# A segment sum over 206,250 edges: 312 sorted groups and 678 raw tiles in place of 324 and 642

**Trace summary.** The page is one execution under the profiler, slowest core; times in us unless marked ns, Lnnn a source line. Parts: engine busy times, 40 slices in busy tenths (PEclk is TensorE's granted clock), DMA queues, the critical chain, the costliest instruction groups (busy, mean ns, idle before and its releaser), DMA issues.

```text
span 1694.1 us, 49821 instructions
## 1 busy us (share of the span) xinstructions
PE 1491.6 (88%) x16835; PEld 1361.5 (80%) x16835; DVE 1307.0 (77%) x3571; ACT 799.1 (47%) x2250; POOL 1041.1 (61%) x1014
## 2 busy tenths in 40 slices
PE   7368889879899889889979979989887999979997
PEld 3157778778789889789979979979886888869996
DVE  8499577697787688688779768768665888858887
ACT  7536568667457457547646656645452000000005
POOL 1223557767777777767777777777777777750000
PEclk9569999999999999999999999999998999989998
DMA  9673456667778788878878878878887999968882
GB/s 320 230 234 105 145 163 207 200 194 252 241 239 281 242 259 273 258 226 271 274 243 270 275 243 262 275 247 258 258 255 221 311 315 313 320 199 229 229 232 84
DMA packets 348014, 408.92 MB, mean 241 GB/s; under 512 B 30099, under 2 KB 237074, under 8 KB 347634
## 3 DMA queue, kind: packets, MB, share of 16 engines
q1 hardware_dynamic: 278966, 259.49, 52.4%
q0 software_dynamic: 48144, 133.61, 21.6%
q10 hardware_dynamic: 20652, 12.64, 2.6%
HBM read 252.47 MB, written 153.16 MB: 239 GB/s over the span
## 4 chain that ended last, share of the span: by engine, by line
PE 46%; POOL 21%; issue 10%; ACT 8%; DVE 8%; DMA 5%; DVEq 1%; SPq 0%; POOLq 0%; ACTq 0%
POOL bounce L548 17%; PE p_sort L1266 8%; PE p_sort L1268 8%; PE p_sort L1245 8%; PE p_sort L1264 7%; PE p_raw L1245 5%; DMA bounce<-rows,row_at 4%; PE p_y L1245 4%; POOL bounce L558 4%; ACT arena L631 2%; ACT pool_w L604 2%; PE p_last L1264 2%; PE p_rank L1209 2%; ACT rows L666 2%; DVE place L1011 1%
## 5 line engine op out<-in xcount | busy, mean ns | idle before, releaser
L548 POOL DMA_INDIRECT bounce<-raw,raw_at x642 | 676.3, 1053 | 195.7 <-issue 195.1
L1268 PE MATMUL p_sort<-byte,place 128*128 128x128 bf16 x3888 | 699.4, 222 | 0.0
L1266 PE MATMUL p_sort<-byte,place 128*128 128x128 bf16 x3888 | 699.3, 221 | 0.0
L1264 PE MATMUL p_sort<-data,place 128*128 128x129 bf16 x2907 | 530.2, 226 | 35.2 <-DVE byte L1004 32.1
L1019 DVE TENSOR_TENSOR onehot<-node_iota,blk 128x596 f32<-128x596 f32 x526 | 408.7, 777 | 145.6 <-PE p_y L1245 65.0
L558 POOL DMA_INDIRECT bounce<-rows,row_at x324 | 340.9, 1052 | 200.6 <-ACT rows L666 127.6
L1266 PEld LDWEIGHTS p_sort<-byte,place 128*128 128x128 bf16 x3888 | 387.3, 100 | 7.6 <-issue 0.3
L1268 PEld LDWEIGHTS p_sort<-byte,place 128*128 128x128 bf16 x3888 | 381.4, 98 | 0.0
L1245 PE MATMUL p_sort<-onehot,blk 128*128 128x149 f32 x2304 | 338.9, 300 | 30.1 <-DVE onehot L1019 26.4
L1245 PEld LDWEIGHTS p_sort<-onehot,blk 128*128 128x128 f32 x2304 | 310.0, 192 | 59.0 <-issue 34.5
L664 ACT CAST rows<-p_last 128x129 bf16<-128x129 f32 x324 | 99.6, 307 | 483.7 <-PE p_sort L1268 356.2
(11 more groups left out here) (216 smaller groups left out, 1315.8 us busy)
## 6 DMA issues: line engine op xcount, KB each, us to landing
blk<-bounce SPq DMA_DIRECT2D x526, 258.0 KB
data<-in_edge_attr_dram SPq DMA_DIRECT2D x161, 384.0 KB
raw<-in_edge_attr_dram SPq DMA_DIRECT2D x83, 384.0 KB
bounce<-zeros SPq DMA_DIRECT2D x5, 2064.0 KB, 18.7
bounce<-raw,raw_at POOLq DMA_INDIRECT x642
raw<-in_edge_attr_dram ACTq DMA_DIRECT2D x24, 384.0 KB
bounce<-zeros SPq DMA_DIRECT2D x22, 258.0 KB, 5.8
bounce<-zeros POOLq DMA_DIRECT2D x21, 258.0 KB, 6.2
```

What stands on the lines that cost most here:

```text
L548: pool.indirect_dma_start(out=bounce_e[:, :], out_offset=bass.IndirectOffsetOnAxis(ap=raw_at[:, n:n + 1], axis=0), in_=raw[:, n // T % RGR ...
L1264: nc.tensor.matmul(upper(g, k), lhsT=lhsT, rhs=tile[:, t, :].bitcast(bf16)[:, 1::2], start=(t == 0), stop=(t == T - 1))
L1266: nc.tensor.matmul(lower(g, k), lhsT=lhsT, rhs=byte1[:, g % SORTS, t, :], start=(t == 0), stop=False)
L1268: last = nc.tensor.matmul(lower(g, k), lhsT=lhsT, rhs=byte0[:, g % SORTS, t, :], start=False, stop=(t == T - 1))
```

**Starting point.**

| | us |
|---|---|
| time, median of 3 runs (1688.35 to 1697.63) | 1695.25 |
| profiled execution: time | 1695.73 |
| profiled execution: span of the instructions | 1694.1 |
| TensorE busy, 16,835 matmuls | 1491.6 (88%) |
| VectorE busy | 1307.0 (77%) |
| ScalarE busy | 799.1 (47%) |
| GpSimd busy | 1041.1 (61%) |
| raw stores, L548, 642 at a mean of 1053 ns | 676.3 |
| stores of sorted rows, L558, 324 at a mean of 1052 ns | 340.9 |

**Reference program.**

```python
# x: 6250 x 128, src: 206250 indices, edge_attr: 206250 x 128, all float32 / int32
agg = segment_sum(edge_attr, src, num_segments=6250)      # one row for each node
h   = concatenate([x, agg], axis=1) @ W1 + b1             # 256 wide
y   = h @ W2 + b2                                         # 128 wide
out = layernorm(x + y)                                    # over the 128 features
```

**Change tried.** Twelve groups more are left raw: 312 sorted groups (`Y`) and 678 raw tiles (`TILES`). Part A is 510 raw tiles instead of 492, part B 168 instead of 150. From group 86 on, 1.8 raw tiles instead of 1.7 are stored with each group. By the formulas of the kernel, `BLOCKS` becomes 523 and `EARLY` 226, and the last segment of blocks, which needs all tiles, has 125 blocks instead of 120; when the loop ends, 188 raw tiles are left instead of 154.

```diff
-    Y = 324
+    Y = 312
 ...
-    PARTS = ((0, 492), (492, TILES))
-    PIECES = ((0, 0, 156), (0, 156, 492), (1, 492, TILES))
+    PARTS = ((0, 510), (510, TILES))
+    PIECES = ((0, 0, 156), (0, 156, 510), (1, 510, TILES))
 ...
     def tiles_after(g):
         slow, fast = max(0, min(g, BLOCK_FROM) - RAW_FROM + 1), max(0, g - BLOCK_FROM)
-        return min((12 * slow + 17 * fast) // 10, TILES)
+        return min((12 * slow + 18 * fast) // 10, TILES)
```

**Outcome.** New time over old: 1.0171, so slower.

| | before | after |
|---|---|---|
| time, median, us | 1696.44 (4 runs, 1688.35 to 1700.88) | 1725.01 (4 runs, 1720.81 to 1727.43) |
| profiled execution: time / span, us | 1695.73 / 1694.1 | 1722.82 / 1721.1 |

The ratio of after to before is 1.0171, with a 95% interval of 1.0126 to 1.0217: the kernel is slower by 28.6 us (the difference of the medians).

What follows compares the result with a forecast made beforehand. The prediction took GpSimd's row of indirect stores, issued one after the other, as the bound. 1695 us plus 32 for 24 more issues, minus 8 for waits, plus 6 for blocks gave 1725 us, range 1710 to 1737.

Steps and rivals of the forecast that it cites:

- The stores bound the woven loop, not TensorE, which is busy for 93% there: From 500 to 1290 us GpSimd's indirect stores issue one after the other, waiting only 19.8 us for rows; other engines wait.
- The pace follows the count and not the bytes: GpSimd's stores, row block or raw tile, each take about 1.33 us, so smaller raw stores help nothing.
- 24 more issues at 1.33 us, plus 32 us: GpSimd's row of stores loses 12 of sorted rows and gains 36 raw ones: plus 32 us.
- The loop's waits for rows shrink, minus 8 us: In the woven loop, more stores for each group take back part of GpSimd's 19.8 us of waits: minus 8 us.
- 188 raw tiles wait behind the loop instead of 154, and the loop ends only 13 us earlier: The loop ends 13 us earlier, but more raw tiles remain, and blocks behind the second part need the last one landed.
- Five more blocks behind the last store, plus 6 us: Behind the last store 125 blocks are summed instead of 120; 13 take 15.0 us there, so plus 6 us.
- TensorE's longer wait costs nothing of its own: TensorE waits longer ahead of the blocks behind the last store; this was put at nothing.
- At the best, all of GpSimd's waits go, with about 10 us of them before 500 us, and it ends at 1703 us: Strongest way to end not slower: GpSimd's loop waits for rows vanish, 32 us shrink to 2, giving 1703 us, not below.

**Why the prediction came out right.**

The main cause of the loss is that the kernel runs at the pace of GpSimd's indirect stores, one after the other, and the change makes them 990 instead of 966. Adding 24 such stores to the kernel before, and nothing else, took it from 1695.8 to 1722.4 us, 26.6 us more, where the change had measured 28.6 (1696.4 to 1725.0). The prediction was 1725 us, within 1710 to 1737. The mechanism held; that the total came out to the microsecond is luck, since the row of stores alone took 1433.6 to 1442.8 us in four profiles of kernels with 990 stores, against 1413.5 with 966. Point by point:

- *The stores bound the woven loop, not TensorE, which is busy for 93% there.* Right in the main. With 12 of the 36 sorting matmuls of each woven group left out, the kernel took 1665.4 us instead of 1695.8. Three matmuls start every 0.17 us, so TensorE would have given back 162 us had it been the bound. It gave back 30.3, and GpSimd still issued a store every 1.31 us, against 1.36 before (its waits for rows are within both). TensorE is thus close behind: less work for it is worth something, but under a fifth of its time.
- *The pace follows the count and not the bytes.* Right for GpSimd's own time behind the loop, where it was tried: 24 added stores of 516 bytes in a partition took a median of 958 ns, and 24 of 2064 bytes 963 ns. The kernel with the large ones took 3.8 us more, less than the runs of either differ among themselves.
- *24 more issues at 1.33 us, plus 32 us.* The price held: the 24 stores added to the kernel before took 24.6 us and 7.3 us of issue, 31.9 in all. But it isn't one number. A store takes 0.96 us and 0.30 us of issue when nothing disturbs it, so 1.26, and more when it starts under a comparison of VectorE; 1.33 is the mean of all. In the kernel after, the last 42 stores ran while VectorE had almost nothing to do, at 954 to 962 ns each, so 4 us under the mean of 1053 that holds before (42 x 0.096). The mean of all stores was 1053 ns before, 1043 after, 1055 in the changed kernel with 1.7 raw tiles for each woven group, and 1056 with the 24 small stores added. The last two had such quiet stores at the end as well, so the low mean of 1043 is in the main what one profile differs from another.
- *The loop's waits for rows shrink, minus 8 us.* This term isn't shown. GpSimd's waits for rows were 5 us less over the whole kernel (127.6 to 122.2) and 2.7 us less between 500 and 1290 us (19.8 to 17.1). But with the 24 stores added behind an unchanged loop they were 17.0 us in the same stretch. Of the 12 us between the 32 of the stores and the 20.1 by which their row grew, these waits are 5 and the low mean duration 7.
- *188 raw tiles wait behind the loop instead of 154, and the loop ends only 13 us earlier.* The mechanism was right. The last store of sorted rows was issued 21 us earlier (1279.7 against 1300.8), not 13, which gains nothing: TensorE then stood for 53.9 us ahead of the last segment instead of 12.1. With 1.7 raw tiles for each woven group as before, the loop ended 22 us earlier still and the kernel took 1727.0 us.
- *Five more blocks behind the last store, plus 6 us.* It was 5.4 us, 151.9 against 146.5, from the last landing to the first matmul of the map. With the row's 20.1 us that is 25.5 of the span's 27.0; the other 1.5 lie ahead of the first store.
- *TensorE's longer wait costs nothing of its own.* Right. Its granted clock over 1500 to 1550 us was 0.58, against 0.86 before, so for part of that stretch it was at the lower of its two levels, 1.2 GHz, after a wait of 54 us; from 1550 us it was 1.00 again. The first three blocks took 1.75 us each, and before the first four took 1.8, so both kernels start this part at the lower clock, and the stretch behind the last landing grew by the five blocks alone. Nor is the clock the cause of the loss. Its mean over the whole kernel was 0.93 after and 0.947 before in the profiled executions, but with the 24 small stores added it was 0.944, and the time was 26.6 us longer all the same.
- *At the best, all of GpSimd's waits go, with about 10 us of them before 500 us, and it ends at 1703 us.* They didn't, and the 10 us are a misreading. In the kernel before 107.8 us of these waits lie before 500 us, 7 of them after 400. So 1703 us wasn't the least that the argument allows. After the change they were 105.1 us there, as the change leaves those early groups as they are. Even with a third of the woven groups' sorting matmuls left out, 9.0 us of waits were left between 400 and 1290 us.

The trade is thus priced by the stores: a sorted group costs one, its three tiles left raw cost three. Twelve groups exchanged are 24 stores more, and what TensorE, VectorE and ScalarE save by it didn't show.

**What to carry to other kernels.**

An engine that issues back to back can be the bound at 61% busy: add the gaps put down to "issue" to its busy time, and see whether the engines with 88% are the ones that wait for it. When a change trades work between engines, count what it adds to that engine's queue. And if several variants share one serial queue, split the span into the queue's own time for its count of items, its waits, and what lies around the queue. A constant rest says only that the change acts before the queue's end; the time for each item and the waits say how.

A total that matches isn't yet a sum that matches: compare the terms with a run that leaves the part in question alone, as two profiles of the same loop can differ by as much as the term.

**What the runs showed of the hardware.**

GpSimd's 128-row indirect store, with nothing of VectorE in its way, takes 0.96 us and the next one can start 0.30 us later, for 516 as for 2064 bytes in a row. The Trainium skill, on the page "Perfetto Trace Analysis", section "DMA Instruction — SWDGE (GPSIMD)", says that such an instruction ends in the profile when its descriptors are written and not when the data has moved. The trace agrees: the 24 large stores were over after a median of 0.96 us and landed after a median of 5.6 us.

More surprising was how much of the time hangs on VectorE's comparisons of 0.78 us, 526 of them. A store that starts well inside one, with more than 0.1 us of it left, ends 0.83 us after it (37 stores behind the loop, 0.82 to 0.84), and took up to 1.56 us behind the loop. A comparison that starts while a store runs isn't slowed: 135 of them took 0.77 to 0.80 us. With the comparison cut to a few columns, the kernel was 51.5 us faster at the same number of stores, and the mean raw store took 979 ns instead of 1053. What part of the 51.5 us is the collision, and what the time that VectorE no longer takes, this run doesn't split; but the busy time of the stores alone fell by 63.4 us (1017.2 to 953.8), while their idle time rose by 12.8 us. What still lengthens stores in the loop can be read from that run's timeline, though no run tried it. Of the 572 stores between 500 and 1260 us, none of the 232 that found VectorE idle took over 1.00 us. Of the 42 that started under three instructions of the ranking (L938, L971, L977) 33 did, and of the 139 that started under the making of `place` (L1011) 31 did.
